# Two transformer layers on one core: batch loops written out, attention copies reordered, first MLP weights moved

## The edit

Every engine loop over batches is replaced by a loop of the Python program, so that each batch has instructions of its own. In an attention step the copies of the query and key parts (proj_high on ScalarE, proj_low on VectorE) move ahead of the probability copies and of the row minima of their pair, and the second value copy moves ahead of the exponentials of pair 3. The MLP's first two chunks of w2 are loaded into shared stage tiles at the end of the attention phase, and the bias copies of its first two hidden groups (ff_pre) are made there as well; the MLP phase starts with both in place. Its DMA queue loads x of batch 1 ahead of weight chunks 4 to 9.

```diff
-def over_four_stages(eng, start, step, finish):
+def over_four_stages(start, step, finish):
...
-    with eng.Fori(0, B // 2 - 2) as i:
-        for par in (1, 0):
-            step(i * 2 + (2 - par), par, True, True, True)
...
+    for n in range(B):
+        step(n, n % 2, n > 0, n < B - 1, n < B - 2)
     finish(B - 1)
...
-def over_two_layers(eng, start, step, finish):
+def over_two_layers(start, step, finish):
...
-    with eng.Fori(0, B // 2 - 1) as i:
-        for par in (1, 0):
-            step(i * 2 + (2 - par), par, 0)
+    for n in range(1, B - 1):
+        step(n, n % 2, 0)
...
+        next_chunks += [(ff_weights["w2"][:, k:k + 2, :], None, None, C) for k in (0, 2)]
...
# attentions, VectorE, step
                     mask_scores(n, par, layer, s)
+                    if s == 2:
+                        proj_low(n, q_hi_done, qT_parts, b_q[layer], 1, 1, q_split)
+                    if s == 3:
+                        proj_low(n, k_hi_done, kT_parts, b_k[layer], 0, 1, k_split)
+                    if s == 6 and next_batch:
+                        proj_low(n + 1, q_hi_done, qT_parts, b_q[later], 1, 0, q_split)
+                    if s == 7 and next_batch:
+                        proj_low(n + 1, k_hi_done, kT_parts, b_k[later], 0, 0, k_split)
                     for h in (2 * s, 2 * s + 1):
                         lowest(n, par, layer, h)
...
# attentions, ScalarE, step
+                    if s == 2:
+                        proj_high(n, q_ps, qT_parts, b_q[layer], 1, 1, q_hi_done)
+                    if s == 3:
+                        proj_high(n, k_ps, kT_parts, b_k[layer], 0, 1, k_hi_done)
+                    if s == 6 and next_batch:
+                        proj_high(n + 1, q_ps, qT_parts, b_q[later], 1, 0, q_hi_done)
+                    if s == 7 and next_batch:
+                        proj_high(n + 1, k_ps, kT_parts, b_k[later], 0, 0, k_hi_done)
                     if s >= 2:
                         for h in (2 * s - 4, 2 * s - 3):
                             prob_copy(n, h)
...
+                    if s == 3:
+                        v_copy(n, par, 1)
                     for h in (2 * s, 2 * s + 1):
                         exps(n, par, h)
...
                     if s == 3:
                         ln_out(n + 1, 0, later)
-                        v_copy(n, par, 1)
...
+            def ff_pre(g):
+
+                for c in range(CT):
+                    act.wait_ge(ff_hidden_ps.sem, CT * g + c // 2 * 2 + 2)
+                    act.activation(shared.ff_pre[g][:, c, :], shared.two_banks(2 + 2 * g)[:, c, :], ACT.Identity,
+                                   bias=shared.ff_b1[:, g * CT + c:g * CT + c + 1])
+
             def finish(n):
...
                 mixed_high(n, 1)
-
-            over_two_layers(act, start, step, finish)
+                for g in range(2):
+                    ff_pre(g)
...
# mlp, DMA queue, first
-                sp.dma_start(b1[:, :], weights["b1"]).then_inc(first_in.sem, 16)
+                for staged in split.staged[:2]:
+                    sp.sem_inc(staged.sem, 16)
+                for i in (2, 3):
+                    split.sync_load(sp, i)
                 sp.dma_start(x[0][:, :, :], x_in[0, :, :].rearrange("(t p) c -> p t c", p=P))\
                   .then_inc(x_loaded.sem, 16)
-                for i in range(len(chunks)):
+                sp.dma_start(b2[:, :], weights["b2"].unsqueeze(0).broadcast_to([P, C])).then_inc(b2_in.sem, 16)
+                sp.wait_ge(x_loaded.sem, x_loaded.all(0))
+                sp.sem_inc(passed.sem, 1)
+                load(1, 1)
+                for i in range(4, len(chunks)):
                     split.sync_load(sp, i)
...
# mlp, ScalarE, first
-                pre_copy(0, 0)
+
+                act.sem_inc(pre_done.sem, 2)
```

More of the change, by code:

```diff
@@ L93, in __init__ @@
         self.ff_vecs = sb("ff_vecs", [P, 2, CT])
+        self.ff_b1 = sb("ff_b1", [P, FF // P])
+        self.stage = [sb(f"stage{i}", [P, CT * L]) for i in range(4)]
+        self.ff_pre = [self.stage[2 + i][:, :].rearrange("p (c l) -> p c l", l=L) for i in range(2)]
         self.banks = ctx.enter_context(nc.psum_tensor("shared_banks", [P, 8, C], F32))
@@ L100, in two_banks, with over_first_and_batches @@
         return self.banks[:, i:i + 2, :].rearrange("p b (t l) -> p (b t) l", l=l)
-def over_batches(eng, first, step, last):
-    first()
-    with eng.Fori(0, B // 2 - 1) as i:
[L107 to L113, removed]
+def over_first_and_batches(first, step, last):
     first()
     step(0, 0, True)
-    with eng.Fori(0, B // 2 - 1) as i:
-        for par in (1, 0):
-            step(i * 2 + (2 - par), par)
+    for n in range(1, B - 1):
+        step(n, n % 2)
     last(B - 1, 1)
-def over_four_stages(eng, start, step, finish):
+def over_four_stages(start, step, finish):
     start()
-    step(0, 0, False, True, True)
-    with eng.Fori(0, B // 2 - 2) as i:
-        for par in (1, 0):
-            step(i * 2 + (2 - par), par, True, True, True)
-    step(B - 3, 1, True, True, True)
-    step(B - 2, 0, True, True, False)
-    step(B - 1, 1, True, False, False)
+    for n in range(B):
+        step(n, n % 2, n > 0, n < B - 1, n < B - 2)
     finish(B - 1)
@@ L237, with __init__ @@
 class SplitWeights:
-    def __init__(self, ctx, nc, name, sem, chunks, stages=4):
+    def __init__(self, ctx, nc, name, sem, chunks, stages=4, shared=()):
         self.chunks = chunks
         self.STAGES = stages
-        self.stage = [ctx.enter_context(nc.sbuf_tensor(f"{name}_stage{i}", [P, CT * L], F32))
-                      for i in range(self.STAGES)]
+        self.stage = list(shared) + [ctx.enter_context(nc.sbuf_tensor(f"{name}_stage{i}", [P, CT * L], F32))
+                                     for i in range(stages - len(shared))]
         self.staged = [sem(f"{name}_staged{i}", 0) for i in range(self.STAGES)]
@@ L501, in _ @@
             start()
[L502 to L508, removed]
+            for n in range(B):
+                step(n, n % 2, n > 0, n < B - 1, n < B - 3)
             finish(B - 1)
@@ L707, in finish @@
                 gate(n, n % 2)
-            over_four_stages(dve, start, step, finish)
+            over_four_stages(start, step, finish)
         @block.gpsimd
@@ L735, in step @@
                     unit_kv(n + 1, 1 - par, 0)
-            over_four_stages(pool, lambda: unit_kv(0, 0, 0), step, lambda n: None)
+            over_four_stages(lambda: unit_kv(0, 0, 0), step, lambda n: None)
         @block.scalar
@@ L909, in finish @@
                 store(n)
-            over_four_stages(act, start, step, finish)
+            over_four_stages(start, step, finish)
         @block.tensor
@@ L1121, in finish @@
                     output(n, 0, t)
-            over_four_stages(pe, start, step, finish)
+            over_four_stages(start, step, finish)
 def channel_mix(nc, held, x_in, x_out, weights, shared):
@@ L1165, in channel_mix @@
         first_in = sem("first_in", 0)
-        split = SplitWeights(ctx, nc, "cm", sem, chunks)
+        split = SplitWeights(ctx, nc, "cm", sem, chunks, 4, shared.stage)
         passed = sem("passed", 0)
@@ L1436, in over_two_layers @@
     step(B + 1, 1, 1, prev_layer=1, second=True)
[L1437 to L1440, removed]
+    for n in range(B + 2, 2 * B - 1):
+        step(n, n % 2, 1)
     step(2 * B - 1, 1, 1, next_layer=2, next_batch=False)
@@ L1500, in attentions @@
         ff_vecs_in = sem("ff_vecs_in", 0)
-        resplit = SplitWeights(ctx, nc, "at_next", sem, next_chunks, 2)
+        ff_hidden_ps = sem("ff_hidden_ps", 0)
+        resplit = SplitWeights(ctx, nc, "at_next", sem, next_chunks, 2, shared.stage[:2])
         passed = sem("passed", 0)
@@ L1596, in start @@
                 sp.dma_start(shared.ff_vecs[:, :, :], ff_weights["vecs"]).then_inc(ff_vecs_in.sem, 16)
+                sp.dma_start(shared.ff_b1[:, :], ff_weights["b1"]).then_inc(ff_vecs_in.sem, 16)
             def step(n, par, layer, first=False, prev_layer=None, next_layer=None, second_layer=None, ahead=2):
@@ L1608, in step @@
                 if second_layer == 2:
-                    for i in range(8, 10) if next_layer is None else range(10, 14):
+                    for i in range(8, 10) if next_layer is None else range(10, 16):
                         resplit.sync_load(sp, i)
@@ L1617, in finish @@
                 sp.wait_ge(x_stored.sem, x_stored.all(n))
+                for staged in resplit.staged:
+                    sp.wait_ge(staged.sem, 16 * len(next_chunks) // 2)
             start()
             step(0, 0, 0, first=True)
[L1621 to L1624, removed]
+            for n in range(1, B - 2):
+                step(n, n % 2, 0)
             step(B - 2, 0, 0, second_layer=1)
@@ L1627, in _ @@
             step(B, 0, 1, prev_layer=0)
[L1628 to L1631, removed]
+            for n in range(B + 1, 2 * B - 2):
+                step(n, n % 2, 1)
             step(2 * B - 2, 0, 1, second_layer=2)
@@ L1730, in step @@
```

(53 more changed lines are left out.)

## The computation

```python
def attention(q, k, v, mask):                      # 16 heads of 32
    scores = jnp.einsum('bhqd,bhkd->bhqk', q, k) / jnp.sqrt(jnp.float32(HD))
    scores = scores * mask - 10000.0 * (1.0 - mask)
    probs = jax.nn.softmax(scores, axis=-1)
    return jnp.einsum('bhqk,bhkd->bhqd', probs, v)
ln_out = layernorm(hidden_states, ln1_s, ln1_b)
q, k, v = jnp.split(ln_out @ w_qkv + b_qkv, 3, axis=-1)
x = hidden_states + merge_heads(attention(...)) @ w_ao + b_ao
ln_out = layernorm(x, ln2_s, ln2_b)
q = ln_out @ w_q + b_q
k, v = jnp.split(encoder_states @ w_kv + b_kv, 2, axis=-1)
x = x + merge_heads(attention(...)) @ w_co + b_co
ln_out = layernorm(x, ln3_s, ln3_b)
return x + gelu(ln_out @ w1 + b1) @ w2 + b2
```

## Where the time went without the edit

| what | before |
|---|---|
| time, median of 3 | 2086.58 us (2081.33 to 2087.13) |
| the profiled execution | 2090.42 us |
| span of the profile | 2088.6 us, 36030 instructions |
| TensorE (PE) busy | 1870.8 us, 90% |
| VectorE (DVE) busy | 1582.2 us, 76% |
| ScalarE (ACT) busy | 975.4 us, 47% |
| GpSimd (POOL) busy | 487.0 us, 23% |
| mean granted clock of TensorE | 0.954 |
| instruction DMA | 1.72 MB and 0.57 MB in 175 packets |

### Its profile

One profiled execution on the slowest core, in us unless ns is written; L12 is line 12 of the kernel. 1 busy time (PEld: TensorE's weight loads), 2 busy tenths in 40 slices (PEclk: granted clock), 3 DMA queues, 4 the chain that ended last, 5 costly groups with the idle time before them and its releaser, 6 DMA issues. The chain is left out here.

```text
span 2088.6 us, 36030 instructions
## 1 busy us (share of the span) xinstructions
PE 1870.8 (90%) x12938; PEld 1503.4 (72%) x12938; DVE 1582.2 (76%) x2713; ACT 975.4 (47%) x2376; POOL 487.0 (23%) x238
## 2 busy tenths in 40 slices
PE   9879979989985599899898999999899877999998
PEld 7657657657652388778787787777777666898897
DVE  5899998999999477577676778777677756666664
ACT  2323323333322354467676777777677722322321
POOL 1354453554445000000000011111111022233321
PEclk9989999999998799999999999999999898999999
DMA  5455555545553323210101113111112131000000
GB/s 198 112 119 142 144 133 118 145 130 132 141 130 97 126 90 121 102 35 33 33 32 33 52 47 107 47 47 46 48 47 77 59 122 48 21 20 20 20 20 21
DMA packets 65407, 167.75 MB, mean 80 GB/s; under 512 B 9552, under 2 KB 20688, under 8 KB 56400
## 3 DMA queue, kind: packets, MB, share of 16 engines
q1 hardware_dynamic: 60880, 157.06, 26.0%
q10 hardware_dynamic: 4352, 8.39, 1.1%
HBM read 140.27 MB, written 25.17 MB: 79 GB/s over the span
## 5 line engine op out<-in xcount | busy, mean ns | idle before, releaser
L725 POOL TENSOR_TENSOR tm_unit<-tm_unit,tm_kT 128x2040 f32<-128x2040 f32 x64 | 266.6, 4166 | 368.3 <-DVE tm_unit L624 230.5
L1844 ACT ACTIVATE at_prob<-at_low,at_low_min 128x256 f32<-128x256 f32 x512 | 254.2, 500 | 181.5 <-DVE at_low_min L1658 176.7
L1650 DVE TENSOR_TENSOR at_low<-shared_banks,at_mask_neg 128x512 f32<-128x512 f32 x256 | 164.7, 685 | 181.9 <-PE shared_banks L1973 181.8
L617 DVE TENSOR_TENSOR_SCAN tm_unit<-tm_wide,tm_unit 128x512 f32<-128x512 f32 x256 | 291.7, 1201 | 0.4
L269 PE MATMUL shared_banks<-shared_lnT_hi,shared_w_hi 128*128 128x256 f32 x896 | 259.5, 290 | 6.1 <-ACT ff_pre L2355 4.3
L271 PE MATMUL shared_banks<-shared_lnT_hi,shared_w_lo 128*128 128x256 f32 x896 | 254.8, 284 | 0.0
L270 PE MATMUL shared_banks<-shared_lnT_lo,shared_w_hi 128*128 128x256 f32 x896 | 254.7, 284 | 0.0
L1658 DVE CUSTOM_DVE_ANT_0 at_low<-at_low,at_mask_add 128x256 f32<-128x256 f32 x512 | 202.6, 452 | 0.0
L1780 POOL TENSOR_TENSOR at_res<-at_res,at_bo 128x1024 f32<-128x1024 f32 x16 | 38.7, 2417 | 667.6 <-DMA at_res<-x_stage 667.6
L269 PEld LDWEIGHTS shared_banks<-shared_lnT_hi,shared_w_hi 128*128 128x128 f32 x896 | 172.7, 193 | 14.1 <-ACT ff_pre L2355 4.5
L270 PEld LDWEIGHTS shared_banks<-shared_lnT_lo,shared_w_hi 128*128 128x128 f32 x896 | 172.7, 193 | 1.0
(11 more groups left out here) (246 smaller groups left out, 4418.9 us busy)
## 6 DMA issues: line engine op xcount, KB each, us to landing
tm_unit<-v_rows SPq DMA_DIRECT2D x64, 1024.0 KB
at_x<-x_stage SPq DMA_DIRECT2D x16, 512.0 KB, 4.0
at_res<-x_stage SPq DMA_DIRECT2D x16, 512.0 KB
x_stage<-at_res SPq DMA_DIRECT2D x16, 512.0 KB
ff_stage<-in_w SPq DMA_DIRECT2D x10, 512.0 KB, 4.5
cm_x<-x_stage SPq DMA_DIRECT2D x9, 512.0 KB, 5.6
tm_x<-in_x SPq DMA_DIRECT2D x8, 512.0 KB, 15.0
tm_res<-in_x SPq DMA_DIRECT2D x8, 512.0 KB, 12.5
```

The source lines that it names most:

```text
L617: r = dve.tensor_tensor_scan(buf[:, i, :], decays, buf[:, i, :], 0.0, ALU.mult, ALU.add)
L725: pool.tensor_tensor(buf[:, :, 1:L], buf[:, :, 1:L], kT[par][:, c, 1:L].unsqueeze(1).broadcast_to([P, UW, L - 1]), ALU.mult)\
L1650: dve.tensor_tensor(low[h % LIVE][:, :, :], ps_score[h % 2][:, :, :], mask_neg[m][:, :, :], ALU.mult)\
L1844: r = act.activation(prob[h % LIVE][:, t, :], low[h % LIVE][:, t, :], ACT.Exp, bias=low_min[h % LIVE][:, t:t + 1], scale=-1.0, accum_out=r ...
```

## A guess before measuring

The prediction took VectorE to bound the time mix and TensorE the attentions. Its terms, 10, 15, 8, 8 and 6 us, together took 47 us off 2086.6, giving 2040 us, with a range of 2008 to 2072.

## Timing with the edit

Faster: a run takes 2.7% less time than it did.

The kernel after takes 2027.54 us (median of 4, 2025.13 to 2034.85) against 2086.86 us before, a ratio of 0.9728 with a 95% interval of 0.9697 to 0.9759: 59 us less. Times and ratios in this document are of fast runs; three slow runs of the kernel with the MLP's first weights alone (2087.8 to 2089.8 us) are left out. The profiled execution took 2025.65 us, its span 2023.9 us.

A forecast was written before the change was run, and what follows sets the result against it.

The forecast's parts named there:

- MLP's start: At the MLP's start, ScalarE's 14.6 us wait for the bias goes; overlapping the barrier and weight loads, it gives 8 us.
- Loop jumps in the attentions: In the attentions, engines have no instructions ready at loop edges; 3 us at each of five edges, 15 us.
- Value copy: In the attentions, TensorE waits 16.5 us for it over ten batches; placed ahead of the exponentials, about 8 us come back.
- The rival: In the attentions, gaps stay and copies delay exponentials, row minima and transposes, 1.5 us in 16 steps: about 2103 us; chance 0.09.
- GpSimd's issue time in the MLP: In the MLP's chain, 8.08 and 6.78 us of issue; if from loop entry and exit, half returns, 6 us.
- Time mix: In the time mix, one stretch lost 10.9 us of VectorE work; taking loops out returns about that once, 10 us.

## Afterwards

### Why the prediction was right, and where its terms were wrong

The prediction said 2040 us in a range of 2008 to 2072, and the kernel takes 2027.5: 59 us gained where 47 were forecast. The direction and the places were right for the time mix, the attentions and the MLP's start. Two terms were too small and one had a cause that does not exist. That the sum came so near is partly luck: the two attention terms were 20 us short together, while 6 us stood for GpSimd's loops, which cost nothing that shows, and of the time mix's 10 us only a part arrives at its end.

The main cause of the measured outcome is two changes of about equal weight in the attentions, which went from 727.7 to 687.0 us between first and last step: batches written out (22.2 us with them alone) and the second value copy placed ahead of the exponentials (20.6 us with all copies sooner alone; 19.6 us where, with batches written out, this copy is the only one that moves). Of the 40.7 us together 27.8 are idle time of TensorE, and 12.9 are shorter busy time for the same matmuls, at a granted clock of 0.99 instead of 0.97. The MLP's start gave another 9.

- **Loop jumps in the attentions, forecast 15 us, measured 22.2.** The prediction took 3 us at each of five edges of the engines' loops, at which an engine has no instructions ready. The mechanism was read rightly: TensorE stood 3.05 and 2.20 us at a jump with nothing to wait for, each time until 1.81 and 1.40 us after a packet of 16 KB of instructions had landed, and over 15 us its granted clock was 0.77. The size was wrong. It was taken from a stretch with 362 matmuls in 50 us which lies at the change from one attention to the other, where a step is long with no loop at all (52.5 us before, 49.6 after). There are not five costly edges of 3 us but three jumps: in the kernels with the copies sooner the steps there are 52.2, 51.7 and 49.9 us with loops and 44.9, 44.9 and 46.0 without, 18 us together. Entry and exit of a loop show no such step. With loops put back on TensorE alone the attentions lost 9.2 us, so TensorE's own jump is about half of it.
- **Value copy, forecast 8 us, measured 20.6.** The waits before showed TensorE idle 16.5 us for the second value copy over ten batch steps, and the prediction took half of that. The row left out six steps, whose wait stood in a neighbouring row for the same matmuls under "issue", 9.2 us, and ends just as close behind the copy: 25.7 us over 16 steps. All of it went, since the copy fits beside TensorE's transposes (0.60 us within their 1.04 us). A new wait of 12.4 us in all for the layer norm's output took some of it back, and 5.5 us of shorter busy time came on top.
- **The rival, copies that hold up the exponentials at 1.5 us a step and make the kernel slower, did not come.** It is not empty, though: with the value copy put back and the query and key copies still sooner, the kernel took 2077.1 us and the attentions 736.8, against 705.5 with all copies late; 24.5 of these 31.3 us are TensorE's longer busy time at a granted clock of 0.95 instead of 0.99. With the value copy sooner, the query and key copies make no difference (2027.5 us with and without).
- **MLP's start, forecast 8 us, measured 8.8** (73.9 to 65.1 us up to the first store; 9.5 us with this part alone). The bias copies already made and the first chunks of w2 already loaded are part of it; another seems to be the load of the second batch of x, which now stands ahead of six weight chunks. How the gain divides among them was not tried.
- **GpSimd's issue time in the MLP, forecast 6 us from loop entry and exit: this step failed.** In the chain that ended last GpSimd stood 8.08 us at the MLP's start and 6.78 us at its end, and the prediction took half of both. The 8.08 us became 8.17 with the loops written out alone and 2.92 with the MLP's part of the change alone. They were a wait for VectorE's statistics, and VectorE had waited 5.1 us for x behind the weight chunks. The 6.78 us are 6.78 in all of these kernels; what they are stays open. From first to last store the MLP takes 319.3 us before and 318.6 after.
- **Time mix, forecast 10 us: the jump is there, and its gain arrives in part.** The prediction read one poor stretch, VectorE busy 78.08 of 90 us, as a loop's edge. The time mix's only jump lies in it. There TensorE stood 7.84, 6.72 and 3.73 us in the three traces with loops, and VectorE waited 9.00, 6.58 and 3.45 us for it; the five traces without loops have no such pause of TensorE. The step from one batch's first scan (VectorE's recurrence) to the next takes 85.6, 84.8 and 81.7 us there, and 74.5 to 76.2 without loops, 8.9 us less in the mean. From the first scan of batch 0 to that of batch 7 it is 549.6 to 552.9 us with loops and 539.3 to 546.1 without, 8 us less in the mean. At the end less is left: from the first scan to the channel mix's first load it is 638.8 to 644.0 us with loops and 630.8 to 641.6 without, 4.2 us less in the mean with ranges that overlap. The last batch, whose scans take 56.1 to 58.7 us with loops and 56.1 to 65.9 without, gave part of it back, and why was not tried.

### What to carry to other kernels

A loop's price is paid at its jumps, and is read from the step times: list the start of one instruction of each step, and look for the steps that are longer than their neighbours at the loop's period. Look there also for instruction packets that bunch: the attentions' jumps had them and stopped TensorE, which then lost clock as well, and the MLP's had none and cost nothing, so writing out the MLP's loop bought nothing. When an in-order engine makes several copies, put first the one for which the bounding engine waits, and add up that engine's wait from all its rows, those under "issue" for the same matmuls too. A wait of TensorE that recurs in every step can cost more in clock than in idle time: 28.8 and 21.0 of the 49.8 us when the value copy alone was put back into the changed kernel.

### What was not expected of the hardware

A jump's pause comes twice on TensorE, 3.05 us and, behind eight of twelve score matmuls, again 2.20 us, where the kernel before runs all engines in loops; with loops on TensorE alone it was one pause of 2.81 us. The MLP's loops cost nothing that shows: its stores, but for the last, are 46.2 to 46.5 us apart with loops and 46.1 to 46.6 without. TensorE got no packet of instructions there for 206 us with loops (none from 1837.0 to 2043.3 us), so nothing was fetched at those jumps. An estimate of the loops' sizes, from the packets' pace in the kernel after: two MLP batches take 4 to 5 packets of 16 KB (one in 18 to 23 us over 93 us), two attention steps 6 to 7 (13 from 919.8 to 1095.3 us). At which length a loop begins to be fetched again was not tried; TensorE's cross-attention loop was fetched again in the kernel before and not in the kernel with TensorE's loops alone.

TensorE is busy without a gap in these MLP steps (185.00 of 185 us before). The page "TensorE: Matmul & The Clock Gate" of the Trainium skill, section "Loop structure matters more than you think", says that the loop nest decides whether matmuls stay warm, and has back-to-back matmuls as its good case. This case's trace agrees: the granted clock is 1.00 through those 185 us and falls to 0.77 over 15 us at a jump in the attentions.
